# Scores of a streamed cross-attention: two of seven key tiles as fp32r products of hi and lo parts, and five weight loads moved behind the last scores

### What is the reference?

```python
def xattn(query, ref, Wq, bq, Wk, bk, Wv, bv):      # query (1, 128, 256), ref (1, 12544, 256)
    norm_fact = 1.0 / np.sqrt(256)
    Q = query @ Wq + bq
    K = ref @ Wk + bk
    V = ref @ Wv + bv
    scores = jnp.einsum('bqh,bkh->bqk', Q, K)
    attn = jax.nn.softmax(scores, axis=-1) * norm_fact
    return jnp.einsum('bqk,bkh->bqh', attn, V)

x = x + xattn(layernorm(x), ctx_1024, Wq, bq, Wk, bk, Wv, bv)
x = x + delta_rule_and_moe(layernorm(x), ...)       # qkvz, conv, delta rule, out, router, gate, up, down
x = x + expert_ffn(layernorm(x), ...)               # rw1, rw2, W1, b1, W2, b2 of 8 experts
```

### What does the change do?

Of each group from the fourth on, the first 256 of 896 key columns (two of the seven tiles) are no longer multiplied in fp32. ScalarE copies them into an fp32r hi part (`T_hi`), GpSimd subtracts it for the lo part (`T_lo`), and TensorE adds three fp32r products, as `attend` does; `G` gets hi and lo parts once. The other 192 columns of that half and the other half stay in fp32, the whole half being first now. The parts lie where the five later weight parts go, so these are loaded behind the last scores. On TensorE the loop over the groups is written out.

```diff
+SPLIT = 2 * P
...
+            overlay.enter_context(nc.sbuf_tensor("first_parts", [P, FIRST_PARTS * PART_N], F32))
+            T_parts = [overlay.enter_context(nc.sbuf_tensor(f"ctxT_{part}", [P, 2 * DC * SPLIT], F32R)) for part in ("hi", "lo")]
+            G_parts = [overlay.enter_context(nc.sbuf_tensor(f"G_{part}", [P, D], F32R)) for part in ("hi", "lo")]
...
+        Tv = [part[:, :].rearrange("p (b c k) -> p b c k", b=2, c=DC) for part in T_parts]
... SyncE
+            sp.wait_ge(s["scores_ready"], NG)
             for i in range(FIRST_PARTS, LATE_PARTS):
                 part(i, "late2_in")
-            sp.wait_ge(s["scores_ready"], NG)
             for j in range(SLOTS):
... GpSimd
-            with pool.Fori(0, 3) as i:
+            def ctxT_lo_parts(g, r):
+
+                pool.wait_ge(s["T_hi"], g - 2)
+                nc.gpsimd.tensor_tensor(Tv[1][:, r % 2], ringT[:, r, :, 0:SPLIT], Tv[0][:, r % 2], ALU.subtract).then_inc(s["T_lo"], 1)
+
+            ctx_lo_parts(0, 0)
+            ctx_lo_parts(1, 1)
+            with pool.Fori(0, 2) as i:
                 for j in range(RING):
-                    ctx_lo_parts(i * RING + j, j)
-            for g in range(3 * RING, NG - 1):
-                ctx_lo_parts(g, g % RING)
+                    ctxT_lo_parts(i * RING + (j + 3), (j + 3) % RING)
+                    ctx_lo_parts(i * RING + (j + 2), (j + 2) % RING)
+            for g in range(2 * RING, NG - 3):
+                ctxT_lo_parts(g + 3, (g + 3) % RING)
+                ctx_lo_parts(g + 2, (g + 2) % RING)
... TensorE
-            def scores(g, r, filled, first=False):
+            def scores(g, r, filled, first=False, split=True):
...
-                for hf in range(2):
-                    last = wide(bank[2 * (r % 2) + hf][:, 0:HALF], lambda c: G[:, c * P:(c + 1) * P],
-                                lambda c: ringT[:, r, c, hf * HALF:(hf + 1) * HALF])
+                b = 2 * (r % 2)
+                last = wide(bank[b + 1][:, 0:HALF], lambda c: G[:, c * P:(c + 1) * P], lambda c: ringT[:, r, c, HALF:GK])
+                plain = SPLIT if split else 0
+                last = wide(bank[b][:, plain:HALF], lambda c: G[:, c * P:(c + 1) * P], lambda c: ringT[:, r, c, plain:HALF])
+                if split:
+                    pe.wait_ge(s["T_hi"], g - 2)
+                    terms = [(u, v, c) for u, v in ((0, 0), (1, 0), (0, 1)) for c in range(DC)]
+                    for i, (u, v, c) in enumerate(terms):
+                        if i == 2 * DC:
+                            pe.wait_ge(s["T_lo"], g - 2)
+                        last = nc.tensor.matmul(bank[b][:, 0:SPLIT], half(G_parts[u], c), Tv[v][:, r % 2, c, :],
+                                                start=(i == 0), stop=(i == len(terms) - 1))
                 last.then_inc(s["scores_ready"], 1)
...
-            with pe.Fori(0, 2) as i:
-                for j in range(RING):
-                    r = (j + 2) % RING
-                    scores(i * RING + (j + 2), r, i * 16 + (32 if j >= 2 else 16))
-                    attend(i * RING + j, j)
-                    probs_transposes(i * RING + (j + 1))
-            for g in range(2 * RING, NG - 3):
+            scores(2, 2, 16, split=False)
+            attend(0, 0)
+            probs_transposes(1)
+            pe.wait_ge(s["g_done"], 4)
+            for g in range(1, NG - 3):
                 scores(g + 2, (g + 2) % RING, 16 * ((g + 2) // RING + 1))
... ScalarE
+            act.wait_ge(s["g_done"], 2)
+            nc.scalar.activation(G_parts[0][:, :], G, ACT.Copy).then_inc(s["g_done"], 1)
+            def ctxT_hi_parts(g, r, filled):
+
+                act.wait_ge(ctxT_in[r], filled)
+                act.wait_ge(s["scores_ready"], g - 1)
+                nc.scalar.activation(Tv[0][:, r % 2], ringT[:, r, :, 0:SPLIT], ACT.Copy).then_inc(s["T_hi"], 1)
+
             with act.Fori(0, 2) as i:
                 for j in range(RING):
                     exps(i * RING + (j + 1), (j + 1) % RING)
+                    ctxT_hi_parts(i * RING + (j + 3), (j + 3) % RING, i * 16 + (32 if j >= 1 else 16))
                     probs_hi_parts(i * RING + (j + 1))
                     ctx_hi_parts(i * RING + (j + 2), (j + 2) % RING, i * 16 + (32 if j >= 2 else 16))
... VectorE
+            dve.wait_ge(s["g_done"], 3)
+            V.tensor_tensor(G_parts[1][:, :], G, G_parts[0][:, :], ALU.subtract).then_inc(s["g_done"], 1)
```

More of the change, by code:

```diff
@@ L80, in perceiver @@
         E_sb = sb("early_sb", EARLY_N)
+        with ExitStack() as overlay:
+            overlay.enter_context(nc.sbuf_tensor("first_parts", [P, FIRST_PARTS * PART_N], F32))
+            T_parts = [overlay.enter_context(nc.sbuf_tensor(f"ctxT_{part}", [P, 2 * DC * SPLIT], F32R)) for part in ("hi", "lo")]
+            G_parts = [overlay.enter_context(nc.sbuf_tensor(f"G_{part}", [P, D], F32R)) for part in ("hi", "lo")]
         W_sb = sb("late_sb", LATE_N + W_SLOTS * EXPERT_N)
@@ L199, in perceiver @@
         names = """early_in tables_in rows_in late_in out_done
-            consts_set warm_set eps_set
+            consts_set eps_set
             late2_in wqk_in dve_chain act_chain pool_chain conv_v y_free mx_done l_done out_ready x_ident aq_done al_low al_middle al_high kn_done xc_done
-            var_done ln_sd ln_xn ln_T ln_xT q_ready q_done q_done_dve g_ready g_done g_done_act qb_ready qb_done bv_ready
-            ctx_hi ctx_lo last_lo probsT_hi scores_ready max_ready exp_done alpha_done probs_transposed probsT_lo pv_done acc_done
+            var_done ln_sd ln_xn ln_T ln_xT q_ready q_done q_done_dve g_ready g_done qb_ready qb_done bv_ready
+            T_hi T_lo ctx_hi ctx_lo last_lo probsT_hi scores_ready max_ready exp_done alpha_done probs_transposed probsT_lo pv_done acc_done
             o_T o_copied att_ready
@@ L352, in _ @@
         def _(pool):
-            nc.gpsimd.memset(warm[:, :], 1.0).then_inc(s["warm_set"], 1)
+            nc.gpsimd.memset(warm[:, :], 1.0).then_inc(s["eps_set"], 1)
             nc.gpsimd.memset(s_("eps", 0, 1), LN_EPS).then_inc(s["eps_set"], 1)
@@ L447, in tick @@
                     nc.tensor.matmul(bank[7][0:64, 0:64], warm[:, 0:64], warm[:, 0:64], start=True, stop=True)
-            pe.wait_ge(s["warm_set"], 1)
+            pe.wait_ge(s["eps_set"], 1)
             keep_warm(8)
@@ L510, in attend @@
                 last.then_inc(s["pv_done"], 1)
-            pe.wait_ge(s["g_done"], 1)
-            pe.wait_ge(s["g_done_act"], 1)
-            scores(0, 0, 16, first=True)
+            pe.wait_ge(s["g_done"], 2)
+            scores(0, 0, 16, first=True, split=False)
             pe.wait_ge(s["qb_done"], 2)
-            scores(1, 1, 16, first=True)
+            scores(1, 1, 16, first=True, split=False)
             probs_transposes(0, first=True)
-            with pe.Fori(0, 2) as i:
-                for j in range(RING):
-                    r = (j + 2) % RING
-                    scores(i * RING + (j + 2), r, i * 16 + (32 if j >= 2 else 16))
-                    attend(i * RING + j, j)
-                    probs_transposes(i * RING + (j + 1))
-            for g in range(2 * RING, NG - 3):
+            scores(2, 2, 16, split=False)
[3 more added lines that the diff above has]
+            for g in range(1, NG - 3):
                 scores(g + 2, (g + 2) % RING, 16 * ((g + 2) // RING + 1))
@@ L773, in link @@
                 act.wait_ge(s["act_chain"], chain[0])
-            act.wait_ge(s["eps_set"], 6)
+            act.wait_ge(s["eps_set"], 7)
             nc.scalar.activation(s_("spare", 0, 1), s_("eps", 3, 4), ACT.Sqrt).then_inc(s["act_chain"], 1)
@@ L788, in _ @@
             act.wait_ge(s["g_ready"], 1)
-            nc.scalar.activation(G[:, 0:P], bank[6][:, 0:P], ACT.Copy).then_inc(s["g_done_act"], 1)
+            nc.scalar.activation(G[:, 0:P], bank[6][:, 0:P], ACT.Copy).then_inc(s["g_done"], 1)
             def exps(g, r, first=False):
@@ L828, in _ @@
                 exps(g + 1, (g + 1) % RING)
+                ctxT_hi_parts(g + 3, (g + 3) % RING, 16 * ((g + 3) // RING + 1))
                 probs_hi_parts(g + 1)
```

### Where does the old version spend its time?

The page is one execution under the profiler, slowest core; times in us unless marked ns, Lnnn a source line. Parts: engine busy times, 40 slices in busy tenths (PEclk is TensorE's granted clock), DMA queues, the critical chain, the costliest instruction groups (busy, mean ns, idle before and its releaser), DMA issues.

```text
span 235.6 us, 4164 instructions
## 1 busy us (share of the span) xinstructions
PE 223.4 (95%) x1537; PEld 190.3 (81%) x1537; DVE 138.4 (59%) x328; ACT 134.2 (57%) x251; POOL 106.0 (45%) x67
## 2 busy tenths in 40 slices
PE   7989999999999989779998999999999999999994
PEld 7747777777777767679987999874689999999993
DVE  3236555555555555625996777516144749977784
ACT  5145666665555557325795576636315858766570
POOL 1065566666666667330599940000000535555450
PEclk9999999999999999999999999999999999999999
DMA  6999999999999991699800000000000585970000
GB/s 207 370 425 415 417 417 420 415 420 418 419 418 418 405 424 78 239 432 420 334 3 3 0 3 0 1 3 0 0 0 3 181 335 200 406 307 3 3 0 22
DMA packets 8531, 52.92 MB, mean 225 GB/s; under 512 B 953, under 2 KB 1218, under 8 KB 6466
## 3 DMA queue, kind: packets, MB, share of 16 engines
q1 hardware_dynamic: 8514, 52.69, 55.8%
HBM read 52.56 MB, written 0.13 MB: 224 GB/s over the span
## 4 chain that ended last, share of the span: by engine, by line
PE 76%; DVE 9%; DMA 6%; ACT 4%; issue 2%; SPq 1%; POOL 1%; ACTq 0%; DVEq 0%; POOLq 0%
PE psum L440 34%; PE psum L508 14%; PE psum L744 8%; PE psum L435 7%; DMA late_sb<-in_ctx_T 6%; PE psum L639 3%; PE psum L626 2%; PE psum L431 2%; PE psum L668 2%; PE psum L695 1%; DVE work L1167 1%; DVE ring L1205 1%; DVE ring L1190 1%; DVE w_lo L1341 1%; POOL ring L387 1%
## 5 line engine op out<-in xcount | busy, mean ns | idle before, releaser
L368 POOL TENSOR_TENSOR ctx_lo<-ring,ctx_hi 128x1792 fp32r<-128x1792 f32 x13 | 52.5, 4035 | 39.8 <-ACT ctx_hi L808 39.8
L423 POOL TENSOR_TENSOR h_lo<-ring,h_hi 128x512 fp32r<-128x512 f32 x16 | 24.8, 1550 | 66.9 <-ACT h_hi L1000 61.0
L440 PE MATMUL psum<-late_sb,work 128*128 128x448 f32 x112 | 44.7, 542 | 1.2 <-DMA late_sb<-in_ctx_T 1.2
L440 PEld LDWEIGHTS psum<-late_sb,work 128*128 128x128 f32 x112 | 20.2, 190 | 18.1 <-issue 17.6
L815 ACT ACTIVATE probsT_hi<-psum 128x512 fp32r<-128x512 f32 (+1 forms) x28 | 13.7, 541 | 31.9 <-PE psum L435 31.9
L1060 DVE TENSOR_REDUCE smalls<-psum 128x1 f32<-128x896 f32 x14 | 15.3, 1092 | 23.1 <-PE psum L440 23.1
L440 PE MATMUL psum<-xT,late_sb 128*128 128x128 f32 x224 | 26.2, 276 | 0.1
L440 PEld LDWEIGHTS psum<-xT,late_sb 128*128 128x128 f32 x224 | 25.5, 192 | 0.3 <-DVE xT L1311 0.3
L808 ACT ACTIVATE ctx_hi<-ring 128x1792 fp32r<-128x1792 f32 x13 | 22.1, 1698 | 2.7 <-DMA ring<-in_ctx 2.7
L508 PE MATMUL psum<-ctx_hi,probsT_hi 128*128 128x256 f32 x98 | 20.6, 326 | 2.5 <-DVE probsT_lo L1084 2.5
L1084 DVE TENSOR_TENSOR probsT_lo<-psum,probsT_hi 128x512 fp32r<-128x512 f32 (+1 forms) x28 | 16.2, 620 | 7.4 <-ACT probsT_hi L815 7.4
(11 more groups left out here) (243 smaller groups left out, 420.3 us busy)
## 6 DMA issues: line engine op xcount, KB each, us to landing
late_sb<-in_ctx_T SPq DMA_DIRECT2D x14, 896.0 KB, 14.0
ring<-in_ctx SPq DMA_DIRECT2D x14, 896.0 KB, 12.8
late_sb<-in_late SPq DMA_DIRECT2D x10, 825.0 KB, 12.5
late_sb<-in_experts SPq DMA_DIRECT2D x8, 1024.0 KB, 6.3
late_slots<-in_experts SPq DMA_DIRECT2D x8, 1024.0 KB, 7.8
early_sb<-in_early SPq DMA_DIRECT2D x1, 512.0 KB, 3.7
early_sb<-in_early SPq DMA_DIRECT2D x1, 465.0 KB, 17.6
work<-in_levels SPq DMA_DIRECT2D x1, 416.0 KB, 20.0
```

The lines of the kernel that those rows point to most:

```text
L368: nc.gpsimd.tensor_tensor(ctxNv[1][:, r % 2], ring[:, r], ctxNv[0][:, r % 2], ALU.subtract).then_inc(s["ctx_lo"], 1)
L423: nc.gpsimd.tensor_tensor(hT[1][:, e % 2, at, :], h32[:, at, :], hT[0][:, e % 2, at, :], ALU.subtract).then_inc(s["h_lo_done"], 1)
L440: last = nc.tensor.matmul(o, lhs(c), rhs(c), start=(c == 0), stop=(c == n - 1))
```

### What were the times without the change?

| | before |
|---|---|
| time, median of 3 runs | 237.54 us (237.29 to 237.7) |
| the profiled execution's own time | 237.44 us |
| its span in the profile | 235.6 us |
| TensorE busy (matmul) | 223.4 us, 95% |
| VectorE, ScalarE, GpSimd busy | 138.4, 134.2, 106.0 us |
| granted TensorE clock, all slices | 9 of tenths (1.00 by stage) |
| HBM read | 52.56 MB |
| stage from 25 to 85 us: TensorE busy | 60.00 of 60 us |

### What happened to the run time?

About level: a run takes 0.45% less time than it did.

| | before | after |
|---|---|---|
| time, median | 237.63 us (16 executions, 236.86 to 239.2) | 236.49 us (16 executions, 235.88 to 237.92) |
| ratio after to before | | 0.9955, 95% interval 0.9942 to 0.9969 |
| the profiled execution's own time | 237.44 us | 236.64 us |
| its span in the profile | 235.6 us | 234.5 us |
| own time above the span, mean | 1.81 us (34 executions beside the first four runs below, 1.75 to 1.87) | 2.14 us (16 executions, 2.11 to 2.18) |

What follows compares the result with a forecast made beforehand. TensorE alone was taken to bound the steady part at 6.29 us a group. A scores stage of 2.88 us instead of 3.01 saves 0.13 us in eleven groups, about 1.4 us, giving 236.1 us, range 235.6 to 237.0.

Steps and rivals of the forecast that it cites:

- the mechanism: TensorE alone sets the steady period, 6.29 us a group, so what leaves TensorE in a group leaves the end.
- the sum: TensorE's new scores stage 2.88 us in place of 3.01, 0.13 us from each of eleven groups, about 1.4 us.
- The price of the stage: TensorE's scores: four whole passes 1.50 us, four of 192 columns 0.66, six fp32r matmuls 0.72, together 2.88 us.
- The hidden work: ScalarE's copy fits its 2.55 us idle; GpSimd's 1.55 us subtraction is ready at about 70.2, TensorE asks at about 71.1.
- The strongest way to a slower end: GpSimd's subtraction takes 2.6 us, its group 6.64 us, end near 241.3 us; chance of slower by over 0.2%: 0.09.
- The loads: Five moved weight loads start after the scores and serve a stage much later; counted at nothing.

Runs made afterwards that it cites:

- the first four runs below: Fp32 product put back (237.88 us), TensorE's loop put back (236.55), G's parts made earlier (236.53), all against the changed kernel; late loads moved in the kernel before (237.37).

### Why was the prediction nearly right, and what it missed?

The prediction was 236.1 us with a range of 235.6 to 237.0; the time is 236.49 us. The direction and the mechanism were right, and the gain was put at 1.4 us where 1.1 was measured. Two misses ran against each other by luck: the chain of waits gave 1.55 us where the sum had 1.4, and 0.33 us were lost outside it. Either alone would have left the time inside the range.

**Main cause.** TensorE alone sets the time of the attention, and the change takes about 0.15 us from its period in each of eleven groups, 6.29 us before and 6.14 after. It is the scores stage that is shorter: 3.01 us before, 2.16 us of fp32 passes and 0.71 us of fp32r matmuls after. Eleven times 0.15 us is 1.65 us; less a wait of 0.1 us that occurs once, told below, that is the 1.55 us by which the attention is shorter in the traces, from the third scores stage to the first maximum behind the last one (77.21 us before, 75.66 after). With the 256 columns multiplied in fp32 again and all the rest of the change kept, that stretch is 77.29 us and the kernel takes 237.88 us.

**The price of the stage.** The sum had 1.50 us for four whole passes, 0.66 for four of 192 columns and 0.72 for six fp32r matmuls, 2.88 us, from the pace of the 448-column passes, of passes of 128 columns and of attend's fp32r matmuls; it took 0.13 us from a group. Measured: 2.87 us for the stage and about 0.15 us a group, which over eleven groups makes 0.2 us more than was forecast. The 0.165 us that the sum had for a pass of 192 columns came out right, (2.16 - 1.50) / 4 = 0.165; a straight line between the two known widths, 0.117 and 0.376 us, would have given 0.169, and the prediction did not say how it came to the lower value. The gain is so small because three products of 256 columns at 0.12 us, each with two chunks, replace a product of the same 256 columns that cost 0.21 us for each chunk and pass: 0.71 us in place of 3.01 - 2.16 = 0.85.

**The hidden work.** The prediction let GpSimd's new subtraction take 1.55 us, after a group of the same size, and end 0.9 us before TensorE asks. It took 1.285 us and ended 0.97 us before; ScalarE's copy took 0.635 us in its idle time. The strongest way to a slower end, a subtraction of 2.6 us that makes GpSimd the slowest engine, did not come: its two subtractions take 4.06 + 1.28 us of a period of 6.14.

**The loads.** The five moved weight loads were counted at nothing, and with them alone moved the kernel took 237.37 us against 237.51 of before (ratio 0.9982 to 1.0025), with the attention at 77.21 us as before.

**What was missed.** Two terms, both give-backs. The smaller: VectorE's single subtraction, for the lo part of G, has no term in the prediction and no reason why it should hide; it ran into GpSimd's subtraction, took 4.08 us and made TensorE wait 0.1 us once, a wait that is gone when G's parts are made earlier (the subtraction 0.42 us, the attention 75.53 us). The larger lies outside the profiler's span. An execution's own time is 1.81 us longer than its span before and 2.14 us after, with ranges that do not touch, 0.33 us in all. The sum counted only what the chain of waits shows. With both, 1.55 us (the 0.1 us is already in it) less 0.33 gives 1.22 us, inside the measured 0.74 to 1.38.

What makes the 0.33 us is left open. It is not the product (2.12 us with the 256 columns multiplied in fp32 again), not the written-out loop (2.13 us with TensorE's loop put back in the changed kernel) and not the moved loads (1.82 us with them alone). With G's hi and lo parts made and those of the two key tiles left out it stays at 1.81 us, with the tiles' parts made and G's left out it is 1.88, and only both together bring 2.12 to 2.14. So it does not add up from the two groups of instructions. Nor does it follow the packets that the traces show on the instruction queues: 17 in the kernel before and 17 with the loop put back, 19 in the changed kernel and 19 without G's parts. No run here shows the cause.

The third scores stage began 0.41 us later in the profile after than in the one before. That looked like a cost of the change and is most likely chance: eight profiles have 17.86 to 18.40 us there, and both the earliest and the latest come from kernels that keep a loop on TensorE. In the changed kernel the written-out loop does have a worth: with TensorE's loop over the groups put back the attention took 75.95 us in place of 75.66, and the first stage in the loop took 0.15 us of issue and 2.42 us in place of 2.26. The kernel before enters its loop at the third scores stage, where TensorE waits for a load until 17.91 us in any case; that the entry costs nothing there is likely, and not shown.

### What carries over to other kernels?

Where one engine alone stands in the chain of waits, the pace of its own rows can price a change of its instructions closely, here a stage to 0.01 us: sum the new stage from the nearest widths, and only then ask whether the helpers have idle time in the right place. An fp32 product of a fixed tile replaced by three fp32r products gains only one part in six here, so the gain is soon eaten by what comes with it. Give every added instruction a place, also one that runs only once: ask which engine is busy beside it. Compare the own time with the span in many executions, since a part of a change's cost can lie where no chain looks. And read one profile's start as one draw: put it beside the profiles of several kernels before blaming the change.

### What did the runs show of the hardware that was not expected?

VectorE's subtraction of 128x256 with both inputs in SBUF took 0.42 us with GpSimd idle, and 4.08, 4.07, 4.07 and 4.06 us in four kernels (the changed one; it with the fp32 product put back; it with the loop put back; the one before with G's parts added) where GpSimd's subtraction of 128x1792 was under way. GpSimd paid in its turn: in the changed kernel its next subtraction, which begins 0.34 us before VectorE's ends at 20.59 + 4.08 = 24.67 us, took 1.47 us where the median of its kind is 1.285,

```profile
24.33 1.47 POOL L379 TENSOR_TENSOR ctxT_lo<-late_sb,ctxT_hi 128x512 fp32r<-128x512 f32 x1
```

and with G's parts made earlier none of them took more than 1.29 us. VectorE's subtraction that has one input in PSUM took the same time beside GpSimd and without it: in the kernel after its pair took 1.16 us in all beside GpSimd's new subtraction, which runs from 68.16 to 69.44 us in the timeline,

```profile
68.28 1.16 DVE L1115 TENSOR_TENSOR probsT_lo<-psum,probsT_hi 128x512 fp32r<-128x512 f32 x2 [0.59 <-ACT probsT_hi L836]
```

and 1.16 us in the kernel before, where GpSimd was idle from 68.61 to 70.85 us:

```profile
68.84 1.16 DVE L1084 TENSOR_TENSOR probsT_lo<-psum,probsT_hi 128x512 fp32r<-128x512 f32 x2 [0.58 <-ACT probsT_hi L815]
```

The Trainium skill, in "SBUF — State Buffer", section "Who interferes with whom", states that a VectorE instruction with two SBUF inputs contends with a GpSimd instruction that reads SBUF, and that the order of issue decides who is blocked. This case's traces agree: GpSimd's instruction began 0.26 us ahead and took 4.06 us, no longer than one at 70.30 us in the same kernel, and VectorE's ended 0.28 us after it.

The time outside the profiler's span is steady to a few hundredths in one kernel (1.75 to 1.87 us before, 2.11 to 2.18 after) and differs by 0.33 us between two kernels that do almost the same. The span of the profiled pair fell by 1.1 us, which looks like the measured gain; but a start later by 0.41 us stands in it, by chance as it seems, and the 0.33 us stand outside it. Over many executions the median span fell from 235.7 us (34 of the kernel before) to 234.35 us (16 of the changed one), 1.35 us.
